# Taking the last fourteen gathers of a max pass one by one, on one Trainium2 core

## Chip, cores and metric

The kernel runs on one core of one Trainium2 chip. The metric is the device time of one execution in microseconds. The kernel before takes 8508.87 us (median of three runs, 8494.25 to 8510.06).

## The reference, cut to what matters

A graph of 3125 nodes with 32 features and 100000 edges goes through four message passing layers. The change lies in the second one, which makes ten max passes:

```python
def step(f, _):
    up = jnp.maximum(f[edge_dst] - f[edge_src], 0.0) * sqrt_w
    inf_norm = jax.ops.segment_max(up, edge_src, num_segments=n)
    inf_norm = jnp.maximum(inf_norm, 0.0)
    return (f + inf_norm, None)
out, _ = jax.lax.scan(step, signal, None, length=itr)   # itr = 10
```

For each node the largest weighted rise over its edges is found, and added to the node's features. A pass needs all features that the pass ahead of it made.

## The kernel before

The edges are sorted beforehand into 125 buckets: five groups of destination nodes (g, 0 to 4) by 25 blocks of 128 source nodes (h, 0 to 24). A pass is one round of the loop at L1345, and goes through 58 steps. In each, TensorE finds the features of both ends of 2048 edges by one-hot matmuls (L1435, L1446) and forms their difference (L1458), ScalarE moves the parts out of PSUM (L1494), and VectorE weighs (L1517), takes a running maximum along the edges (L1523) and turns it (L1532); the result is stored to `best_dram`. VectorE also writes the one-hots of two steps ahead (`make_hot`, L1310), those of the next pass's first two steps among them (L1552 to L1554).

GpSimd collects the results. For each bucket, in the fixed order `BUCKET_ORDER` (by the step in which a bucket is expected to end), it waits until that step's results are stored, and gathers 128 rows of 32 numbers, one per node of the block, with an indirect DMA (L1398) into `group_best[:, g, h, :]`. Each of the five groups has one semaphore, `ends_in[g]`.

The end of a pass is VectorE's (L1545 to L1560). It first forms what crosses from one quarter of the edges to the next (L1548, L1551), then writes the ten one-hots, and then, group by group:

```python
for g in LAST_ENDS:
    dve.wait_ge(ends_in[g], 16 * HI)
    link(V.tensor_tensor(cross_best[:, :, :], cross_best[:, :, :], group_best[:, g, :, :], ALU.max))
link(V.tensor_tensor(rows[:, :, :], rows[:, :, :], cross_best[:, :, :], ALU.add))
split_rows(link, rows)
```

`split_rows` (L203 to L210) is four instructions, which split the fp32 features into three bf16 parts (`parts`) for the matmuls of the next pass. Each of these ten instructions covers all 25 blocks, 800 numbers on each of 128 partitions. `link` (L165) ends each instruction with an increment of a semaphore and has VectorE wait for it, so that an instruction starts only when the one ahead of it has written its result. Behind this stands the barrier of all engines at the end of a phase (L151 to L158), and only then can the next pass begin.

Of the kernel before, what the change touches and what calls it, by code (L numbers as in the profile page):

```python
# [25 lines left out]
ALU, ACT, AX = mybir.AluOpType, mybir.ActivationFunctionType, mybir.AxisListType  # L26
# [3 lines left out]
HI = -(-N // P)  # L30
# [30 lines left out]
DST_GROUPS = HI // DST_BLOCKS  # L61
# [21 lines left out]


BUCKET_ORDER = sorted(range(BUCKETS), key=expected_step)
LAST_ENDS = sorted(range(DST_GROUPS), key=lambda g: max(BUCKET_ORDER.index(i) for i in range(g * HI, (g + 1) * HI)))


KEPT_SUBS = tuple(range(1, STEP_SUBS, 2))
# [25 lines left out]
def program(nc, x, src, dst, edge_weight, conv_w, conv_b, wc, bg, W1, b1, W2, b2, W3, b3, W4, b4, out):  # L115
# [55 lines left out]
    with ctx:  # L171
        def sb(name, shape, dt=F32, stack=ctx):
            return stack.enter_context(nc.sbuf_tensor(name, shape, dt))
# [11 lines left out]
        best_row = sb("best_row", [P, BUCKETS], U32)  # L185
# [6 lines left out]
        rows = sb("rows", [P, HI, D])  # L192
# [10 lines left out]
        def split_rows(link, of, cols=slice(0, HI)):  # L203

            left, of = spare[:, cols, :], of[:, cols, :]
            V = nc.vector
            link(V.tensor_copy(parts[:, cols, 0, :], of))
            link(V.tensor_tensor(left, of, parts[:, cols, 0, :], ALU.subtract))
            link(V.tensor_copy(parts[:, cols, 1, :], left))
            link(V.tensor_tensor(parts[:, cols, 2, :], left, parts[:, cols, 1, :], ALU.subtract))  # L210
# [135 lines left out]
        with ExitStack() as own:  # L346
# [134 lines left out]
            ends_in = [sb(f"ends_in{o}", [P, EF], I32, own) for o in range(2)]  # L481
# [786 lines left out]
        with ExitStack() as own:  # L1268
# [8 lines left out]
            group_best = sb("group_best", [P, DST_GROUPS, HI, D], F32, own)  # L1277
            cross_best = sb("cross_best", [P, HI, D], F32, own)
# [18 lines left out]
            def index_loads(j):  # L1297
                return len([i for i in range(1, j + 1) if i % 2 == j % 2])
# [46 lines left out]
            with nc.Fori(0, 10):  # L1345
                with phase("vec", "index_in0", "index_in1", "source_in0", "source_in1", "factor_in0", "factor_in1", "factor_in2",
                           "hot_ready", "tile_done", "tile_moved", "sum_done", "risen_ready", "best_ready", "turned_ready",
                           "stored0", "stored1", "stored2", "landed", "complete", "picked", "ends_in0", "ends_in1", "ends_in2", "ends_in3", "ends_in4") as (
                        block, vec, index_in0, index_in1, source_in0, source_in1, factor_in0, factor_in1, factor_in2,
                        hot_ready, tile_done, tile_moved, sum_done, risen_ready, best_ready, turned_ready,  # L1350
                        stored0, stored1, stored2, landed, complete, picked, ends_in0, ends_in1, ends_in2, ends_in3, ends_in4):
                    index_in, source_in = (index_in0, index_in1), (source_in0, source_in1)
                    factor_in, stored = (factor_in0, factor_in1, factor_in2), (stored0, stored1, stored2)
                    ends_in = (ends_in0, ends_in1, ends_in2, ends_in3, ends_in4)
                    LAST1 = STEPS1 - 1

                    @block.sync
                    def _(sp):
# [6 lines left out]
                        for k in range(STEPS1 + 2):  # L1365
# [8 lines left out]
                            if k >= 2:  # L1374
                                c = k - 2
                                sp.wait_ge(turned_ready, c + 1)
                                if c:
                                    pass_landed(c - 1)
                        pass_landed(LAST1)
                        sp.wait_ge(tile_done, TILES)  # L1380
# [10 lines left out]
                    @block.gpsimd  # L1391
                    def _(pool):
                        for i in BUCKET_ORDER:
                            steps_of = pool.value_load(bucket_steps[0:1, i:i + 1], min_val=1, max_val=STEPS1)
                            pool.wait_ge(landed, steps_of)
                            pool.sem_inc(complete, 1)
                            g, h = divmod(i, HI)
                            pool.indirect_dma_start(group_best[:, g, h, :], None, best_dram,  # L1398
                                                    bass.IndirectOffsetOnAxis(ap=best_row[:, i:i + 1], axis=0)).then_inc(ends_in[g], 16)
                        for g in range(DST_GROUPS):  # L1400
                            pool.wait_ge(ends_in[g], 16 * HI)

                    @block.tensor
                    def _(pe):
# [60 lines left out]
                        for k in range(STEPS1):  # L1465
                            for q in range(QUADS):
                                blocks = gather(k, q, blocks)
                                if q == 1 and k:
                                    sum_up(k - 1)
                        sum_up(LAST1)  # L1470
                        pe.wait_ge(turned_ready, STEPS1)
                        for q in range(QUADS - 1):
                            last = nc.tensor.matmul(rise[STEPS1 % 2][:, q * D:(q + 1) * D], pick[:, q, :], best_out[LAST1 % 3][:, TILE - D:TILE], start=True, stop=True)
                        last.then_inc(picked, 1)
# [23 lines left out]
                    @block.vector  # L1498
                    def _(dve):
                        link = chain(dve, vec)  # L1500
                        V = nc.vector

                        def hot_block(k, b):
                            if not AHEAD <= k < STEPS1 + AHEAD:
                                return
                            if not b:
                                dve.wait_ge(index_in[k // 2 % 2], 16 * index_loads(k // 2))
                                dve.wait_ge(tile_done, (k - 1) * QUADS)
                            make_hot(k, b, hot_ready)

                        def rise_by_weight(c):
                            if c < 0:
                                return
                            dve.wait_ge(sum_done, c + 1)
                            if c >= AHEAD:
                                dve.wait_ge(factor_in[c % 3], 16 * loads_before(c))
                            V.scalar_tensor_tensor(risen[:, :], rise[c % 2][:, :], 0.0, factor[c % 3][:, :], ALU.max, ALU.mult).then_inc(risen_ready, 1)  # L1517

                        def scan_best(c):
                            if c < 0:  # L1520
                                return
                            dve.wait_ge(risen_ready, c + 1)
                            V.tensor_tensor_scan(best[c % 2][:, :], joined[:, c, :], risen[:, :], best[(c - 1) % 2][:, TILE - 1:TILE] if c else 0.0,  # L1523
                                                 ALU.mult, ALU.max).then_inc(best_ready, 1)

                        def turn_best(c):
                            if c < 0:
                                return
                            if c >= 3:
                                dve.wait_ge(stored[c % 3], 16 * (c // 3))  # L1530
                            dve.wait_ge(best_ready, c + 1)
                            V.transpose(best_out[c % 3][:, :], best[c % 2][:, :]).then_inc(turned_ready, 1)  # L1532

                        for k in range(STEPS1 + 2):
                            for b in range(3 if k < STEPS1 else 0):
                                hot_block(k, b)
                            rise_by_weight(k - 2)
                            if k < STEPS1:
                                hot_block(k, 3)
                            scan_best(k - 2)  # L1540
                            if k < STEPS1:
                                hot_block(k, 4)
                            turn_best(k - 2)

                        dve.wait_ge(picked, 1)  # L1545
                        for q in range(QUADS - 1):
                            to = spare if q else cross_best
                            link(V.tensor_tensor(to[:, :, :], crossing[:, q, :].unsqueeze(2).broadcast_to([P, HI, D]),  # L1548
                                                 rise[STEPS1 % 2][:, q * D:(q + 1) * D].unsqueeze(1).broadcast_to([P, HI, D]), ALU.mult))
                            if q:  # L1550
                                link(V.tensor_tensor(cross_best[:, :, :], cross_best[:, :, :], spare[:, :, :], ALU.max))  # L1551
                        for k in range(STEPS1, STEPS1 + AHEAD):  # L1552
                            for b in range(DST_BLOCKS):
                                hot_block(k, b)  # L1554

                        for g in LAST_ENDS:
                            dve.wait_ge(ends_in[g], 16 * HI)
                            link(V.tensor_tensor(cross_best[:, :, :], cross_best[:, :, :], group_best[:, g, :, :], ALU.max))
                        link(V.tensor_tensor(rows[:, :, :], rows[:, :, :], cross_best[:, :, :], ALU.add))
                        split_rows(link, rows)  # L1560

        marks.close()

# [616 lines left out]
```

## Time and profile before

| | |
|---|---|
| median of three runs | 8508.87 us |
| the profiled execution | 8506.44 us |
| its span, first to last instruction | 8504.7 us |
| ten max passes, each | about 414 us |
| VectorE busy, share of the span | 76% |
| TensorE busy, share of the span | 71% |
| GpSimd's gathers of the passes (L1398) | 1250, mean 1140 ns |

The span and the profiled execution are of the same run; they differ by 1.7 us, which lie around the first and the last instruction. Busy shares are averages over stages that are bound by different things; the change concerns some 17 us at the end of each pass, in which TensorE does nothing. In a timeline a row is a start, a duration, the engine, the line, the operation with its operands, and in brackets how long the engine was idle ahead of it and what released it. Where a row says x2 or x3, neighbouring instructions of one line are merged into it.

### The profile page before, as it was taken

What the parts mean: (1) busy time and instruction counts of PE and PEld (TensorE: products, weight loads), DVE (VectorE), ACT (ScalarE), POOL (GpSimd) and SP (SyncE); (2) the same over time, 40 slices, a digit from 0 to 9 for tenths busy, and PEclk for the clock granted to TensorE, in tenths of its full rate; (3) what the DMA queues carried; (4) which work ended last, traced back from release to release, by engine and by line L of the source; (5) the groups of instructions that cost most, each with busy time, mean ns of one, the idle gap of its engine ahead of it and who ended that gap; (6) DMA issues with size and microseconds to landing.
All of it is one profiled execution on the core that took longest, in us unless ns stands there. A gap on an engine that the chain in (4) does not pass through costs nothing. (4 is left out here: it accounts for less than half of the span.)

```text
span 8504.7 us, 138530 instructions
## 1 busy us (share of the span) xinstructions
PE 6055.5 (71%) x41452; PEld 3077.4 (36%) x41922; DVE 6443.4 (76%) x10345; ACT 3453.5 (41%) x4321; POOL 3270.3 (38%) x2943
## 2 busy tenths in 40 slices
PE   2111248548897979797979797979698989566665
PEld 2100224224343434343434343434354545333332
DVE  8868867438888979898989897879797979644443
ACT  0000002115565656565656565656344434233333
POOL 0017877762333333333324242324100000377775
PEclk9999999769999999999999999999899999777777
DMA  2000039537676767676767676767576767311110
GB/s 94 3 15 1 5 103 308 158 102 236 219 239 215 243 205 246 206 251 204 249 208 249 208 249 205 245 203 255 190 290 225 293 224 291 110 22 29 26 29 25
DMA packets 480539, 1462.17 MB, mean 172 GB/s; under 512 B 109553, under 2 KB 145049, under 8 KB 412582
## 3 DMA queue, kind: packets, MB, share of 16 engines
q1 hardware_dynamic: 228800, 1119.91, 38.2%
q10 hardware_dynamic: 157440, 298.89, 9.8%
q0 software_dynamic: 93568, 33.84, 2.8%
q8 instruction: 432, 7.08, 0.3%
q14 instruction: 299, 2.45, 0.1%
HBM read 1160.35 MB, written 292.22 MB: 171 GB/s over the span
## 5 line engine op out<-in xcount | busy, mean ns | idle before, releaser
L1435 PE MATMUL acc<-dst_hot,parts 128*128 128x512 bf16 x11130 | 2830.8, 381 | 442.6 <-issue 379.9
L1494 ACT ACTIVATE parts_out<-acc 96x1024 bf16<-96x1024 f32 x2320 | 2364.6, 1019 | 1759.3 <-PE acc L1446 1755.5
L1398 POOL DMA_INDIRECT group_best<-best_dram,best_row x1250 | 1425.6, 1140 | 2709.0 <-SPq L1361 2415.5
L1310 DVE TENSOR_SCALAR dst_hot<-dst_rows,node_f 128x2048 bf16<-128x2048 int16 x2910 | 2053.1, 740 | 169.8 <-PE acc L1446 135.6
L1435 PEld LDWEIGHTS acc<-dst_hot,parts 128*128 x11600 | 1048.9, 97 | 1609.3 <-issue 669.7
L914 POOL DMA_INDIRECT gathered<-table_dram,source_index x719 | 826.1, 1149 | 1515.5 <-POOLq L158 1296.7
L309 POOL DMA_INDIRECT got<-edges_dram,record_index x928 | 988.6, 1065 | 839.7 <-DVEq L777 548.9
L1446 PE MATMUL acc<-source,parts 128*128 128x128 bf16 x9280 | 909.0, 221 | 100.7 <-DMA source<-source_dram 97.9
L1446 PEld LDWEIGHTS acc<-source,parts 128*128 x9280 | 624.1, 98 | 735.9 <-issue 314.1
L1523 DVE TENSOR_TENSOR_SCAN best<-joined,best,risen 128x512 f32<-128x512 uint8 x570 | 728.1, 1277 | 0.7
L1517 DVE SCALAR_TENSOR_TENSOR risen<-rise,factor 128x512 f32<-128x512 f32 x580 | 401.1, 692 | 356.3 <-PE rise L1458 295.0
L1768 ACT ACTIVATE found<-rows_found 128x384 bf16<-128x384 f32 x696 | 341.0, 490 | 609.5 <-PE rows_found L1705 609.5
L1723 PE MATMUL sums_by_dst<-dst_hots,edge_message 128*96 128x512 bf16 x1392 | 546.7, 393 | 17.1 <-DVE dst_hots L1798 2.9
L1723 PE MATMUL sums_by_dst<-dst_kept_in,edge_message 128*96 128x512 bf16 x1392 | 552.8, 397 | 0.4
L1798 DVE TENSOR_SCALAR dst_hots<-node_row,dst_col 128x640 bf16<-128x640 int16 x1392 | 486.3, 382 | 31.4 <-PE sums_by_dst L1724 1.5
L600 PE MATMUL hist<-one_high,one_low 125*128 125x125 bf16 (+1 forms) x1600 | 165.1, 297 | 357.4 <-DVEq L684 357.4
L380 PE MATMUL turned<-identity,ping 128*128 128x128 f32 x224 | 55.1, 427 | 511.5 <-DVEq L420 511.5
L1532 DVE STREAM_TRANSPOSE best_out<-best 128x512 f32<-128x512 f32 x580 | 407.8, 703 | 2.1
L1200 ACT ACTIVATE found_first<-rows_found_first 128x384 bf16<-128x384 f32 x232 | 113.7, 490 | 599.0 <-PE rows_found_first L1148 592.5
L1962 PE MATMUL ps<-identity,message 128*128 128x128 f32 x418 | 84.7, 336 | 376.6 <-DVEq L2112 289.7
L386 ACT ACTIVATE ping<-turned 128x1024 f32<-128x1024 f32 x28 | 28.6, 1023 | 785.6 <-PE turned L380 785.6
L1160 PE MATMUL sums_first<-dst_hots_first,found_first 128*96 128x512 bf16 x464 | 198.4, 428 | 206.3 <-DVE dst_hots_first L1249 205.8
(376 smaller groups left out, 7935.9 us busy)
## 6 DMA issues: line engine op xcount, KB each, us to landing
dst_rows<-step_dst_dram SPq DMA_DIRECT2D x291, 1024.0 KB, 4.5
source<-source_dram SPq DMA_DIRECT2D x291, 1024.0 KB, 7.4
dst_kept_in<-dst_hot_dram SPq DMA_DIRECT2D x174, 1280.0 KB, 5.5
best_dram<-best_out ACTq DMA_DIRECT2D x580, 256.0 KB
factor<-step_weight_dram ACTq DMA_DIRECT2D x560, 256.0 KB
sources<-source_dram SPq DMA_DIRECT2D x174, 512.0 KB, 6.5
dst_hot_dram<-dst_kept SPq DMA_DIRECT2D x58, 1280.0 KB, 5.5
src_rows<-step_src_dram SPq DMA_DIRECT2D x58, 512.0 KB
```

What stands on the lines that cost most here:

```text
L309: pool.indirect_dma_start(got[:, n, :], None, edges_dram, bass.IndirectOffsetOnAxis(ap=record_index[:, n:n + 1], axis=0)).then_inc(got_in, 16)
L914: pool.indirect_dma_start(gathered[k % 2][:, t, :], None, table_dram, bass.IndirectOffsetOnAxis(ap=source_index[:, at:at + 1], axis=0)).th ...
L1310: nc.vector.tensor_scalar(hot[k % 2][b][:, :], index_rows[k // 2 % 2][:, k % 2, :], node_f[:, b:b + 1], None, ALU.is_equal).then_inc(hot_r ...
L1398: pool.indirect_dma_start(group_best[:, g, h, :], None, best_dram, bass.IndirectOffsetOnAxis(ap=best_row[:, i:i + 1], axis=0)).then_inc(en ...
L1435: nc.tensor.matmul(acc[n % 3][:, 0:TILE], blocks[b], hot[k % 2][b][:, q * TILE:(q + 1) * TILE], start=(b == 0), stop=(b == DST_BLOCKS - 1))
L1446: last = nc.tensor.matmul(acc[n % 3][:, TILE + j * P:TILE + (j + 1) * P], blocks[DST_BLOCKS + j], source[k // 2 % 2][:, k % 2, at:at + P], ...
L1494: act.activation(moved[n % (2 * QUADS)][:, :], acc[n % 3][0:SPLIT, :], ACT.Copy).then_inc(tile_moved, 1)
L1517: V.scalar_tensor_tensor(risen[:, :], rise[c % 2][:, :], 0.0, factor[c % 3][:, :], ALU.max, ALU.mult).then_inc(risen_ready, 1)
L1523: V.tensor_tensor_scan(best[c % 2][:, :], joined[:, c, :], risen[:, :], best[(c - 1) % 2][:, TILE - 1:TILE] if c else 0.0, ALU.mult, ALU.m ...
L1532: V.transpose(best_out[c % 3][:, :], best[c % 2][:, :]).then_inc(turned_ready, 1)
L1723: nc.tensor.matmul(to[0], message[c % 2][:, i, :], one_hot[:, 0:BANK], start=False, stop=False)
L1798: V.tensor_scalar(dst_hot[n % HOTS2][:, :], node_row[:, :], dst_col[:, s:s + 1], None, ALU.is_equal).then_inc(hot_ready, 1)
```

## The change

The last fourteen buckets of `BUCKET_ORDER` become "late": each has a semaphore of its own (`late_in0` to `late_in13`), on which its gather reports in place of its group's. They belong to groups 1 to 4 and to fourteen different node blocks (0 to 3, 5 to 9, 15 to 18, 24), so that each late block has one late bucket. VectorE's end of a pass now goes in three parts. First come the maxima over what is not late, group by group, in stretches of neighbouring blocks; then the sum and split of the eleven blocks that have no late bucket; then, for each late bucket in order, a wait, its maximum, and the sum and split of its block. The fourteen gathers are the same as before and are issued in the same order.

```diff
-LAST_ENDS = sorted(range(DST_GROUPS), key=lambda g: max(BUCKET_ORDER.index(i) for i in range(g * HI, (g + 1) * HI)))
+LATE = 14
+LATE_BUCKETS = BUCKET_ORDER[-LATE:]
+LATE_NODES = sorted({i % HI for i in LATE_BUCKETS})
+
+
+def early_of(g):
+    return [h for h in range(HI) if g * HI + h not in LATE_BUCKETS]
+
+
+def stretches(blocks):
+    firsts = [h for h in blocks if h - 1 not in blocks]
+    return [slice(h, next(e for e in range(h, HI + 1) if e not in blocks)) for h in firsts]
+
+
+LAST_ENDS = sorted(range(DST_GROUPS), key=lambda g: max(BUCKET_ORDER.index(g * HI + h) for h in early_of(g)))
...
+                            done = late_in[LATE_BUCKETS.index(i)] if i in LATE_BUCKETS else ends_in[g]
                             pool.indirect_dma_start(group_best[:, g, h, :], None, best_dram,
-                                                    bass.IndirectOffsetOnAxis(ap=best_row[:, i:i + 1], axis=0)).then_inc(ends_in[g], 16)
+                                                    bass.IndirectOffsetOnAxis(ap=best_row[:, i:i + 1], axis=0)).then_inc(done, 16)
                         for g in range(DST_GROUPS):
-                            pool.wait_ge(ends_in[g], 16 * HI)
+                            pool.wait_ge(ends_in[g], 16 * len(early_of(g)))
+                        for sem in late_in:
+                            pool.wait_ge(sem, 16)
...
                         for g in LAST_ENDS:
-                            dve.wait_ge(ends_in[g], 16 * HI)
-                            link(V.tensor_tensor(cross_best[:, :, :], cross_best[:, :, :], group_best[:, g, :, :], ALU.max))
-                        link(V.tensor_tensor(rows[:, :, :], rows[:, :, :], cross_best[:, :, :], ALU.add))
-                        split_rows(link, rows)
+                            dve.wait_ge(ends_in[g], 16 * len(early_of(g)))
+                            for some in stretches(early_of(g)):
+                                link(V.tensor_tensor(cross_best[:, some, :], cross_best[:, some, :], group_best[:, g, some, :], ALU.max))
+                        for some in stretches([h for h in range(HI) if h not in LATE_NODES]):
+                            link(V.tensor_tensor(rows[:, some, :], rows[:, some, :], cross_best[:, some, :], ALU.add))
+                            split_rows(link, rows, some)
+                        for n, i in enumerate(LATE_BUCKETS):
+                            g, h = divmod(i, HI)
+                            some = slice(h, h + 1)
+                            dve.wait_ge(late_in[n], 16)
+                            link(V.tensor_tensor(cross_best[:, some, :], cross_best[:, some, :], group_best[:, g, some, :], ALU.max))
+                            if all(later % HI != h for later in LATE_BUCKETS[n + 1:]):
+                                link(V.tensor_tensor(rows[:, some, :], rows[:, some, :], cross_best[:, some, :], ALU.add))
+                                split_rows(link, rows, some)
```

The order of the instructions on VectorE (DVE) at the end of a pass, before, from the last one-hot to the end of the pass; `vec` is the semaphore of `link`:

```order
L1310 TENSOR_SCALAR dst_hot_4<-dst_rows,node_f 128x2048
L1558 TENSOR_TENSOR cross_best<-cross_best,group_best 128x800 [waits ends_in0]
L1558 TENSOR_TENSOR cross_best<-cross_best,group_best 128x800 [waits ends_in3,vec]
L1558 TENSOR_TENSOR cross_best<-cross_best,group_best 128x800 [waits ends_in1,vec]
L1558 TENSOR_TENSOR cross_best<-cross_best,group_best 128x800 [waits ends_in2,vec]
L1558 TENSOR_TENSOR cross_best<-cross_best,group_best 128x800 [waits ends_in4,vec]
L1559 TENSOR_TENSOR rows<-rows,cross_best 128x800 [waits vec]
L207 CAST parts<-rows 128x25x32 [waits vec]
L208 TENSOR_TENSOR spare<-rows,parts 128x800 [waits vec]
L209 CAST parts<-spare 128x25x32 [waits vec]
L210 TENSOR_TENSOR parts<-spare,parts 128x25x32 [waits vec]
```

Ten instructions of 800 numbers, three of which (groups 1, 2 and 4) wait for gathers of the last fourteen.

The same place in the changed kernel, first part, on VectorE, with the maxima over what is not late and the first stretch of blocks without a late bucket (L1581, L221 to L224, the former L1559 and L207 to L210):

```order
L1579 TENSOR_TENSOR cross_best<-cross_best,group_best 128x672 [waits ends_in4]
L1579 TENSOR_TENSOR cross_best<-cross_best,group_best 128x800 [waits ends_in0,vec]
L1579 TENSOR_TENSOR cross_best<-cross_best,group_best 128x160 [waits ends_in1,vec]
L1579 TENSOR_TENSOR cross_best<-cross_best,group_best 128x480 [waits vec]
L1579 TENSOR_TENSOR cross_best<-cross_best,group_best 128x480 [waits ends_in2,vec]
L1579 TENSOR_TENSOR cross_best<-cross_best,group_best 128x192 [waits vec]
L1579 TENSOR_TENSOR cross_best<-cross_best,group_best 128x768 [waits ends_in3,vec]
L1581 TENSOR_TENSOR rows<-rows,cross_best 128x32 [waits vec]
L221 CAST parts<-rows 128x32 [waits vec]
L222 TENSOR_TENSOR spare<-rows,parts 128x32 [waits vec]
L223 CAST parts<-spare 128x32 [waits vec]
L224 TENSOR_TENSOR parts<-spare,parts 128x32 [waits vec]
```

Seven maxima stand where there were five, and the five instructions of sum and split come three times, the second and third time with five blocks (160 numbers) each.

Behind them on VectorE stands the third part, of which the first late bucket and the beginning of the second are shown:

```order
L1587 TENSOR_TENSOR cross_best<-cross_best,group_best 128x32 [waits late_in0,vec]
L1589 TENSOR_TENSOR rows<-rows,cross_best 128x32 [waits vec]
L221 CAST parts<-rows 128x32 [waits vec]
L222 TENSOR_TENSOR spare<-rows,parts 128x32 [waits vec]
L223 CAST parts<-spare 128x32 [waits vec]
L224 TENSOR_TENSOR parts<-spare,parts 128x32 [waits vec]
L1587 TENSOR_TENSOR cross_best<-cross_best,group_best 128x32 [waits late_in1,vec]
```

These six instructions of 32 numbers come fourteen times, so that a pass ends with 7 + 15 + 84 = 106 linked instructions in place of ten.

## Rows read from the trace of the kernel before

**Rows 1.** The profile's page: span, then busy time of each engine.

```profile
span 8504.7 us, 138530 instructions
PE 6055.5 (71%) x41452; PEld 3077.4 (36%) x41922; DVE 6443.4 (76%) x10345; ACT 3453.5 (41%) x4321; POOL 3270.3 (38%) x2943
```

**Rows 2.** Timeline of the end of the first pass, VectorE and TensorE.

```profile
2317.55 6.72 DVE L1310 TENSOR_SCALAR dst_hot<-dst_rows,node_f 128x2048 bf16<-128x2048 int16 x10
2324.19 2.00 DVE L1558 TENSOR_TENSOR cross_best<-cross_best,group_best 128x800 f32<-128x800 f32 x2
2333.01 2.02 DVE L1558 TENSOR_TENSOR cross_best<-cross_best,group_best 128x800 f32<-128x800 f32 x2 [6.81 <-DMA group_best<-best_dram,best_row]
2335.40 0.99 DVE L1558 TENSOR_TENSOR cross_best<-cross_best,group_best 128x800 f32<-128x800 f32 x1 [0.37 <-DMA group_best<-best_dram,best_row]
2336.42 0.99 DVE L1559 TENSOR_TENSOR rows<-rows,cross_best 128x800 f32<-128x800 f32 x1
2337.45 0.99 DVE L207 CAST parts<-rows 128x800 bf16<-128x800 f32 x1
...
2340.51 0.99 DVE L210 TENSOR_TENSOR parts<-spare,parts 128x800 bf16<-128x800 f32 x1
2347.99 1.91 PE L1435 MATMUL acc<-dst_hot,parts 128*128 128x512 bf16 x4 [35.60 <-issue]
```

**Rows 3.** Timeline of GpSimd in the same stretch: four of its last fifteen gathers.

```profile
2307.92 0.94 POOL L1398 DMA_INDIRECT group_best<-best_dram,best_row  x1 [0.30 <-issue]
2309.17 1.61 POOL L1398 DMA_INDIRECT group_best<-best_dram,best_row  x1 [0.30 <-issue]
...
2327.32 0.94 POOL L1398 DMA_INDIRECT group_best<-best_dram,best_row  x1 [0.30 <-issue]
...
2329.81 0.94 POOL L1398 DMA_INDIRECT group_best<-best_dram,best_row  x1 [0.30 <-issue]
```

**Rows 4.** Line L1558 in all ten passes: instructions, and idle time ahead of them.

```profile
L1558 DVE TENSOR_TENSOR cross_best<-cross_best,group_best x50: 971/992/993, 2324.2 to 6060.4; 128x800 f32<-128x800 f32 x50
  DMA group_best<-best_dram,best_row: 71.9, 19
```

**Rows 5.** Timeline of VectorE, end of the last pass: first and last of the ten.

```profile
6049.09 2.00 DVE L1558 TENSOR_TENSOR cross_best<-cross_best,group_best 128x800 f32<-128x800 f32 x2
...
6065.57 0.99 DVE L210 TENSOR_TENSOR parts<-spare,parts 128x800 bf16<-128x800 f32 x1
```

**Rows 6.** Timeline of VectorE in the third layer: linked instructions of 160 numbers.

```profile
6490.08 0.32 DVE L207 CAST parts<-gate 128x160 bf16<-128x160 f32 x1
6490.43 0.33 DVE L208 TENSOR_TENSOR spare<-gate,parts 128x160 f32<-128x160 f32 x1
6490.79 0.32 DVE L209 CAST parts<-spare 128x160 bf16<-128x160 f32 x1
6491.15 0.33 DVE L210 TENSOR_TENSOR parts<-spare,parts 128x160 bf16<-128x160 f32 x1
```

**Rows 7.** Timeline of VectorE near the start: unlinked pair L278, small linked instructions.

```profile
20.98 0.99 DVE L278 TENSOR_TENSOR keys<-keys,edge_id 125x800 int32<-125x800 int32 x1
21.89 0.99 DVE L278 TENSOR_TENSOR keys<-keys,src_id 125x800 int32<-125x800 int32 x1
...
28.07 0.58 DVE L286 CAST sum_parts<-identity 32x32 bf16<-32x32 f32 x3
28.69 0.17 DVE L287 TENSOR_SCALAR minus_parts<-sum_parts 96x32 bf16<-96x32 bf16 x1
```

**Rows 8.** Groups of VectorE by line: instructions of 32 numbers (mean ns behind busy us).

```profile
L958 DVE TENSOR_TENSOR fix<-fix,ps 128x32 f32<-128x32 f32 x1 | 0.2, 188 | 7.1 <-DMA fix<-scan_dram,fix_row 7.1
L662 DVE COPY tmp<-full 128x32 f32<-128x32 f32 x1 | 0.3, 251 | 0.0
```

**Rows 9.** Lines L151, L158 and L1557, 2300 to 2350 us (min/median/max ns).

```profile
L151 POOLq DRAIN  x1: 3412/3412/3412, 2335.6 to 2335.6; - x1
L158 POOLq EVENT_SEMAPHORE_RANGE_CLEAR  x1: 173/173/173, 2342.3 to 2342.3; - x1
L1557 DVEq EVENT_SEMAPHORE  x4: 21/21/21, 2317.9 to 2335.3; - x4
```

**Rows 10.** Stretches: busy us of PE, PEld, DVE, ACT, POOL; granted clock, DMA share, GB/s.

```profile
2312.00:2348.00 36.00, 0.40 (x3) 0.41 (x4) 21.48 (x25) 0.00 (x0) 13.69 (x13) 0.50 0.30 98
2348.00:2351.60 3.60, 3.60 (x14) 1.66 (x15) 0.00 (x0) 1.02 (x1) 0.00 (x0) 0.61 0.99 368
1936.50:1941.20 4.70, 4.61 (x17) 2.11 (x18) 0.00 (x0) 1.02 (x1) 0.00 (x0) 0.50 1.00 413
```

More of the change, by code:

```diff
@@ L1347, in program @@
                            "hot_ready", "tile_done", "tile_moved", "sum_done", "risen_ready", "best_ready", "turned_ready",
-                           "stored0", "stored1", "stored2", "landed", "complete", "picked", "ends_in0", "ends_in1", "ends_in2", "ends_in3", "ends_in4") as (
+                           "stored0", "stored1", "stored2", "landed", "complete", "picked", "ends_in0", "ends_in1", "ends_in2", "ends_in3", "ends_in4",
+                           "late_in0", "late_in1", "late_in2", "late_in3", "late_in4", "late_in5", "late_in6", "late_in7", "late_in8", "late_in9", "late_in10", "late_in11", "late_in12", "late_in13") as (
                         block, vec, index_in0, index_in1, source_in0, source_in1, factor_in0, factor_in1, factor_in2,
                         hot_ready, tile_done, tile_moved, sum_done, risen_ready, best_ready, turned_ready,
-                        stored0, stored1, stored2, landed, complete, picked, ends_in0, ends_in1, ends_in2, ends_in3, ends_in4):
+                        stored0, stored1, stored2, landed, complete, picked, ends_in0, ends_in1, ends_in2, ends_in3, ends_in4,
+                        late_in0, late_in1, late_in2, late_in3, late_in4, late_in5, late_in6, late_in7, late_in8, late_in9, late_in10, late_in11, late_in12, late_in13):
                     index_in, source_in = (index_in0, index_in1), (source_in0, source_in1)
@@ L1354, in program @@
                     ends_in = (ends_in0, ends_in1, ends_in2, ends_in3, ends_in4)
+                    late_in = (late_in0, late_in1, late_in2, late_in3, late_in4, late_in5, late_in6, late_in7, late_in8, late_in9, late_in10, late_in11, late_in12, late_in13)
                     LAST1 = STEPS1 - 1
```

## Prediction

> **What bounds it now.** The page says first that no engine is full: VectorE is busy for 76% of the span and TensorE for 71% [rows 1]. So I went to the stage that the change touches. The timeline of the first pass's end shows VectorE writing ten one-hots until 2324.2 us, doing two maxima, standing idle for 6.81 us until a gather lands, doing two more, waiting 0.37 us, and then doing the last maximum, the sum and the four splits back to back until 2340.51 + 0.99 = 2341.50 [rows 2]. TensorE's first matmul of the next pass comes at 2347.99, 35.60 us after its last work. Those 6.5 us behind VectorE are the barrier and the start of the loop; every engine waits for VectorE there, so each microsecond on VectorE's tail is a microsecond of the kernel, ten times.
>
> The gathers explain the idle time. The last one is issued from 2329.81 to 2330.75 [rows 3], and the maximum of its group starts at 2335.40: 4.65 us to land. The third last ends at 2328.26 and releases VectorE at 2333.01, 4.75 us. Over all ten passes this idle time is 71.9 us [rows 4], 7.19 us a pass: the most that filling the wait could return.
>
> VectorE's tail, from the first maximum to the end of the last split, is 17.31 us in the first pass [rows 2] and 6066.56 - 6049.09 = 17.47 us in the last [rows 5]. The first one without its 7.18 us of waiting is 10.13 us of work; with the mean wait, 17.32 us a pass. That is what the new tail is held against.
>
> **What the change costs, part by part.** The work is cut into 106 instructions, so the price of a small linked one decides. Linked instructions of 800 numbers start 2337.45 - 2336.42 = 1.03 us apart [rows 2]; by the merged rows it is 1.02. Those of 160 numbers start 1.07 / 3 = 0.357 us apart [rows 6]. The 640 numbers between them cost 0.667 us, 1.042 ns each, which leaves 1.024 - 0.833 = 0.190 us that every linked instruction pays whatever its size. At 32 numbers that gives 0.223 us. The trace has it nearly directly: one maximum-like instruction of 128x32 lasts 188 ns [rows 8], and with the gap of 0.03 us that the long ones show is 0.22 us. For the cast to bf16 the nearest row is three linked casts of 32x32 in 28.69 - 28.07 = 0.62 us, 0.207 us each [rows 7]. I take 0.223 us for a two-operand instruction of 32 numbers and 0.207 us for a cast.
>
> - Early maxima, seven instructions with 3552 numbers in all: 7 x 0.190 + 3552 x 1.042 ns = 5.03 us. No wait stands in them: the last early bucket is the gather at 2307.92 [rows 3], and with 4.75 us to land it is there at 2313.6, long before 2324.19.
> - Eleven blocks without a late bucket: two stretches of five blocks, 10 x 0.357 = 3.57 us, and one of a single block, 3 x 0.223 + 2 x 0.207 = 1.08 us; together 4.65 us. Up to here VectorE is busy 9.68 us, until 2333.87. This fills the former wait.
> - Late buckets: 4 x 0.223 + 2 x 0.207 = 1.306 us each, fourteen times 18.28 us. VectorE reaches late bucket n at 2333.87 + 1.306 n. The first late gather has landed by then (issued 2309.17), and the last is reached at 2350.85, where it landed at 2335.40. So none of the fourteen waits should stop VectorE; the bound has changed from the landing to the number of instructions.
> - The waits themselves: a second wait of an instruction is a separate entry of VectorE's queue, 21 ns [rows 9]. Before, the gap between maxima that have one is no larger than elsewhere, so I take nothing; the bound is 14 x 0.021 = 0.3 us a pass.
> - GpSimd waits for fourteen more semaphores behind its last gather. It does so while VectorE works, and its drain of 3.41 us ends at 2339.0 [rows 9], now far ahead of VectorE's end. Were VectorE quick, this drain would be the next thing late.
> - The clear of the phase's semaphores takes 173 ns on the barrier's path [rows 9]; for 40 of them instead of 26 I add 0.1 us a pass, with nothing and 0.2 us as bounds. Loads of SyncE are not moved.
> - TensorE's idle stretch grows. Its granted clock reads 0.50 while idle and starts the pass there [rows 10], 1.2 of 2.4 GHz; the first 3.6 us of the second pass had 0.61, and the first 4.7 us of the first pass, after a different wait, 0.50. It is at the lower level either way, so I add nothing, and allow 0.9 us a pass up or down, the difference of the two starts of a pass.
>
> **The sum.** 5.03 + 4.65 + 18.28 - 0.03 (no gap behind the last) = 27.93 us in place of 17.32 us: 10.6 us a pass, 106 us in ten, and 1 us for the clears. On the profiled execution's own time, 8506.44 us, that is 8614 us. That execution lies 2.4 us under the median of the runs shown, which is less than I can resolve. Less than 0.2%, 17 us, could not be told from no change here.
>
> The Trainium skill ("Perfetto Trace Analysis", section on optimizing Scalar/DVE operations) holds that breaking up instructions may let work finish sooner where Vector is not saturated but causes bubbles on other engines. By that rule this change would gain up to the wait that is filled, 7.19 us a pass. The rows speak against it here: 96 more instructions at 0.190 us are 18.2 us.
>
> **Rivals.** *The fixed part is hidden.* If small instructions overlapped, they would pay less. Two instructions of 800 that are not linked start 0.91 us apart [rows 7], 0.077 us above their 0.833 us of numbers. All 106 handle 8000 numbers, 8.33 us, so the tail would be 8.33 + 106 x 0.077 = 16.5 us: 0.8 us less a pass, 8499 us, no change. The point from which it decides is (17.32 - 8.33) / 106 = 0.085 us. Against it: all 106 are linked, and three rows of linked instructions agree on about 0.19 us.
>
> *The wait is filled and the pass ends earlier.* With a fixed part near 0.06 us the tail would be 8.33 + 106 x 0.06 = 14.7 us, ending at 2338.9, where GpSimd's drain ends too (2339.0): 2.5 us less a pass, 8481 us, faster. The Trainium skill ("VectorE: DVE Perf Modes", the TRN2 errata section) gives 58 cycles plus one per number for such an instruction, which would be an estimate of 0.060 us for the fixed part and lead to this case. The measured durations do not bear it out: that formula makes 891 ns of 800 numbers, where the rows have 990 ns.
>
> *Small instructions are dearer.* One copy of 128x32 took 251 ns [rows 8]. With 0.251 + 0.03 us for each of the 84 the tail would be 33.3 us, 16 us more a pass: 8667 us. For it: a dense stream of 84 so short instructions occurs nowhere in the trace. Against it: the other rows lie near 190 ns, and that copy may read another memory.
>
> **How the numbers follow.** My forecast, 8614 us, gets 0.90; dearer instructions 0.05; a hidden fixed part 0.03; a filled wait 0.02. The lower bound of a linked instruction is its fixed part, 0.190 us: 84 of them make 16.0 us, a tail of 25.6 us, +83 us, 8590 us. The upper end goes to 0.25 us for each, the copy's own duration: 21.0 us, a tail of 30.7 us, +134 us, and 9 us for the clock: 8649 us. The range 8590 to 8649 us leaves out the two cases without loss and most of the dearer one. So: faster 0.02, same 0.03, slower 0.95.
>
> **What would show it.** In the profile of the changed kernel: no idle time ahead of the maxima (71.9 us before); 840 instructions of 32 numbers for the late buckets at about 0.19 us each, starting 0.21 to 0.22 us apart; the tail 28 us from the first maximum to the last split; GpSimd's last gather and its drain long over when VectorE ends; TensorE's idle stretch about 46 us instead of 35.6 us. I am wrong if the small instructions start less than 0.1 us apart, if a late wait still stops VectorE, or if the next pass starts sooner behind VectorE's end.

## The result, and the profile after

The changed kernel is slower: 8626.98 us (median of six runs, 8605.60 to 8629.73) against 8505.97 us, a ratio of 1.0139 with an interval of 1.0126 to 1.0152, that is 107 to 129 us more. Measured a second time (below) the ratio was 1.0120, 1.0105 to 1.0135.

The page of the changed kernel, to be held against [rows 1]:

```profile
span 8639.5 us, 139739 instructions
PE 6049.8 (70%) x41452; PEld 3076.6 (36%) x41922; DVE 6588.9 (76%) x11305; ACT 3453.4 (40%) x4321; POOL 3269.2 (38%) x2943
```

VectorE has 960 instructions more, 96 in each pass, and is busy for 145.5 us more; nothing else has grown. The timeline of VectorE and TensorE at the end of the first pass shows where, against [rows 2]:

```profile
2321.01 6.72 DVE L1324 TENSOR_SCALAR dst_hot<-dst_rows,node_f 128x2048 bf16<-128x2048 int16 x10
2327.65 5.06 DVE L1579 TENSOR_TENSOR cross_best<-cross_best,group_best 128x672 f32<-128x672 f32 x7
2332.74 0.19 DVE L1581 TENSOR_TENSOR rows<-rows,cross_best 128x32 f32<-128x32 f32 x1
...
2337.44 0.19 DVE L1587 TENSOR_TENSOR cross_best<-cross_best,group_best 128x32 f32<-128x32 f32 x1
2337.66 0.19 DVE L1589 TENSOR_TENSOR rows<-rows,cross_best 128x32 f32<-128x32 f32 x1
2337.89 0.18 DVE L221 CAST parts<-rows 128x32 bf16<-128x32 f32 x1
2338.10 0.19 DVE L222 TENSOR_TENSOR spare<-rows,parts 128x32 f32<-128x32 f32 x1
2338.33 0.18 DVE L223 CAST parts<-spare 128x32 bf16<-128x32 f32 x1
2338.54 0.19 DVE L224 TENSOR_TENSOR parts<-spare,parts 128x32 bf16<-128x32 f32 x1
2338.77 0.19 DVE L1587 TENSOR_TENSOR cross_best<-cross_best,group_best 128x32 f32<-128x32 f32 x1
...
2355.88 0.19 DVE L224 TENSOR_TENSOR parts<-spare,parts 128x32 bf16<-128x32 f32 x1
2362.68 1.88 PE L1455 MATMUL acc<-dst_hot,parts 128*128 128x512 bf16 x4 [46.83 <-issue]
```

The idle time of 6.81 us is gone, no row of the tail has a bracket. What stands in its place is the long row of small instructions: the late buckets begin at 2337.44 and come 1.33 us apart, fourteen of them until 2356.07. The tail is 2356.07 - 2327.65 = 28.42 us where it was 17.31, and TensorE's idle stretch has grown from 35.60 to 46.83 us. All ten tails of this profile are between 28.42 and 28.5 us long, since nothing in them waits.

That no late wait stops VectorE is read from the line of the late maxima, against [rows 4]. It has 140 instructions, and nothing stands under the words on idle time:

```profile
L1587 DVE TENSOR_TENSOR cross_best<-cross_best,group_best x140: 191/191/193, 2337.4 to 6204.5; 128x32 f32<-128x32 f32 x140
its engine sat idle before it (us, times) until:
who waited for it (us, times):
```

GpSimd's timeline has the last gather of the first pass here:

```profile
2333.83 0.94 POOL L1416 DMA_INDIRECT group_best<-best_dram,best_row  x1 [0.30 <-issue]
```

The instructions of GpSimd behind it at the barrier, and VectorE's entries for the late waits, against [rows 9]:

```profile
L165 POOLq COMPARE_BRANCH  x1: 33/33/33, 2339.3 to 2339.3; - x1
L165 POOLq DRAIN  x1: 3412/3412/3412, 2339.4 to 2339.4; - x1
...
L172 POOLq EVENT_SEMAPHORE_RANGE_CLEAR  x1: 242/242/242, 2356.8 to 2356.8; - x1
...
L1586 DVEq EVENT_SEMAPHORE  x14: 21/21/21, 2337.1 to 2354.6; - x14
```

GpSimd is through with its waits at 2339.3, when VectorE has done one late bucket and part of the second, and its drain ends at 2342.8, 13 us ahead of VectorE. The clear has gone from 173 to 242 ns [rows 9].

### The profile page after: what moved, and what is told of

It reads as the page before. It is cut to its first block and busy times, and to the rows that moved or that the text cites. A ratio compares the mean times of both kernels' runs of the same rounds, so it can differ in the third digit from the quotient of the medians.

```text
span 8639.5 us, 139739 instructions
## 1 busy us (share of the span) xinstructions
PE 6049.8 (70%) x41452; PEld 3076.6 (36%) x41922; DVE 6588.9 (76%) x11305; ACT 3453.4 (40%) x4321; POOL 3269.2 (38%) x2943
```

## The experiments

Theory A is the prediction's: the tail is bound by the number of linked small instructions, and the fixed part is paid since each waits for the result of the one ahead. Theory B: the fixed part belongs to every instruction, linked or not. Theory C: the fourteen semaphores and waits cost the time. Theory D, of the later runs: the change lengthens the rest of a pass too. Each ratio is against the kernel before on the same chip; the tail is from the first maximum to the end of the last split, 17.37 us in the mean of ten for before and 28.4 us for the changed kernel.

**The same 84 instructions by stage.** Fourteen chains of six, each instruction waiting for the one of its own chain:

```diff
-                        for n, i in enumerate(LATE_BUCKETS):
...
+                        link.by_stage([[lambda n=n, i=i: late_max(n, i)] + sum_and_split(slice(i % HI, i % HI + 1))
+                                       for n, i in enumerate(LATE_BUCKETS)])
...
+        def by_stage(chains):
+            done = [0] * len(chains)
+            for s in range(max(len(c) for c in chains)):
+                for j, steps in enumerate(chains):
+                    if s < len(steps):
+                        if s:
+                            engine.wait_ge(sem, done[j])
+                        count[0] += 1
+                        done[j] = count[0]
+                        steps[s]().then_inc(sem, 1)
+            engine.wait_ge(sem, count[0])
```

> The same 84 small instructions of the late buckets, ordered by stage (fourteen maxima, fourteen sums, and so on), each waiting only for the instruction fourteen places ahead of it. Theory A, the fixed 0.19 us is paid because each instruction waits for the result of the one ahead: the small ones start about 0.11 us apart (0.077 us from the unlinked pair of rows 7, and 0.033 us of numbers), the 84 take 9.3 us in place of 18.6, the tail is 19.1 us, the time about 8534 us. Theory B, the fixed part belongs to each instruction whatever it waits for: still 0.22 us apart, tail 28.4 us, 8627 us. Theory C, it is the fourteen waits and semaphores that cost: the waits are all still there, 8627 us.

Measured: 8510.04 us, ratio 1.0010 (1.0001 to 1.0019). The timeline of VectorE, late part of the first pass:

```profile
2335.22 1.42 DVE L1608 TENSOR_TENSOR cross_best<-cross_best,group_best 128x32 f32<-128x32 f32 x13
2337.32 0.19 DVE L1608 TENSOR_TENSOR cross_best<-cross_best,group_best 128x32 f32<-128x32 f32 x1 [0.68 <-DMA group_best<-best_dram,best_row]
2337.43 1.51 DVE L1598 TENSOR_TENSOR rows<-rows,cross_best 128x32 f32<-128x32 f32 x14
2338.84 1.29 DVE L1599 CAST parts<-rows 128x32 bf16<-128x32 f32 x14
2340.04 1.53 DVE L1600 TENSOR_TENSOR spare<-rows,parts 128x32 f32<-128x32 f32 x14
2341.46 1.31 DVE L1601 CAST parts<-spare 128x32 bf16<-128x32 f32 x14
2342.64 1.54 DVE L1602 TENSOR_TENSOR parts<-spare,parts 128x32 bf16<-128x32 f32 x14
```

Fourteen sums take 2338.84 - 2337.43 = 1.41 us, 0.10 us each where they were 0.22 apart, and fourteen casts 1.20 us. One instruction still lasts about 0.19 us; they overlap. The wait for the last landing is back (0.68 us). The tail is 2344.18 - 2325.44 = 18.74 us. Theories B and C fall: same instructions, same late waits, and all but about 7 us of the loss (1 to 16 by the interval) are gone. Theory A's tail of 19.1 us was near; its 8534 us was 24 us too high, and does not follow from that tail, which is 1.7 us a pass over the one of before and makes about 8520 us.

**Fewer instructions, same waits.** The late maxima stay one by one, sum and split go over stretches of late blocks:

```diff
-                            if all(later % HI != h for later in LATE_BUCKETS[n + 1:]):
-                                link(V.tensor_tensor(rows[:, some, :], rows[:, some, :], cross_best[:, some, :], ALU.add))
-                                split_rows(link, rows, some)
+                        for some in stretches(LATE_NODES):
+                            link(V.tensor_tensor(rows[:, some, :], rows[:, some, :], cross_best[:, some, :], ALU.add))
+                            split_rows(link, rows, some)
```

> The fourteen waits and maxima stay one by one, but sum and split of the late blocks come in the four stretches that these blocks form (4, 5, 4 and 1 blocks): 34 linked instructions in place of 84. Theories A and B, the number of instructions is the cost: 14 x 0.223 + 2 x 5 x 0.323 + 5 x 0.357 + 1.1 = 9.2 us in place of 18.6, tail 19.0 us, about 8523 us. Theory C, the waits cost: near 8627 us.

Measured: 8515.33 us, ratio 1.0018 (1.0005 to 1.0031); the tail is 18.8 us in every pass. The fourteen linked maxima, from their timeline:

```profile
2336.38 3.14 DVE L1587 TENSOR_TENSOR cross_best<-cross_best,group_best 128x32 f32<-128x32 f32 x14
2339.55 0.29 DVE L1589 TENSOR_TENSOR rows<-rows,cross_best 128x128 f32<-128x128 f32 x1
2339.87 0.23 DVE L221 CAST parts<-rows 128x128 bf16<-128x128 f32 x1
```

3.17 us for fourteen is 0.226 us each, late waits included. The fifty linked maxima of the same size further down have no late wait and also come 0.226 us apart, so a late wait that is already met adds nothing that can be seen. Theory C falls here too; the 8523 us of the others lies in the interval (8507 to 8529 us).

**The semaphores alone.** VectorE does the ten instructions of before, each group's maximum behind its own and its late semaphores:

```diff
+                            for n, i in enumerate(LATE_BUCKETS):
+                                if i // HI == g:
+                                    dve.wait_ge(late_in[n], 16)
+                            link(V.tensor_tensor(cross_best[:, :, :], cross_best[:, :, :], group_best[:, g, :, :], ALU.max))
```

> The fourteen semaphores, the gathers that report on them, GpSimd's waits and the longer clear stay; VectorE waits for all of them, but in the ten instructions of the kernel before. Theories A and B: tail 17.4 us, 8507 us, at most 3 us more. Theory C, semaphores and waits cost: near 8627 us; if they carry only what the tail does not explain (about 10 us), 8516 us.

Measured: 8499.21 us, ratio 1.0002 (0.9991 to 1.0012). The tail is 17.3 us, and the next pass's first matmul comes 6.74 us behind it in the mean of nine, where it was 6.76. Semaphores, waits and the longer clear cost nothing that can be seen.

**The instructions alone.** The kernel before with fifty more:

```diff
+                        for _ in range(50):
+                            link(V.tensor_tensor(spare[:, 0:1, :], cross_best[:, 0:1, :], cross_best[:, 0:1, :], ALU.max))
                         link(V.tensor_tensor(rows[:, :, :], rows[:, :, :], cross_best[:, :, :], ALU.add))
```

> The kernel before with fifty linked maxima of 128x32 into scratch put behind the last group's maximum; nothing else differs. Theories A and B: 50 x 0.223 = 11.15 us a pass, tail 28.5 us, 8618 us if nothing else grows, 8627 us if the longer idle stretch of TensorE also makes the rest of a pass longer. Theory C, small instructions are not the cost: 8506 us.

Measured: 8610.76 us, ratio 1.0127 (1.0108 to 1.0145). They stand in the first pass's timeline as one row:

```profile
2344.77 11.26 DVE L1560 TENSOR_TENSOR spare<-cross_best 128x32 f32<-128x32 f32 x50
2356.07 0.99 DVE L1561 TENSOR_TENSOR rows<-rows,cross_best 128x800 f32<-128x800 f32 x1
```

0.226 us each, and 108 us in ten passes. Fifty linked small instructions whose result nothing uses reproduce the loss. None of them reads what another of them wrote: the spacing comes with the wait of `link`, without any result being passed on.

**The changed kernel again.**

> The changed kernel once more, on the chip of the three beside it. The tail, 28.42 us in all ten passes of its first profile, explains +111 us. Theory A: +108 to +115 us again, passes outside the tail as long as before (377 to 378 us from the end of a tail to the next crossing maximum). Theory D, the change also lengthens the rest of a pass (380.7 us in its first profile, in three passes 385): that stretch is over 380 us in the mean again, and the time +130 us.

Measured: 8612.26 us, ratio 1.0120 (1.0105 to 1.0135), +105 us. The stretch from TensorE's first matmul of a pass to VectorE's first crossing product (the former L1548), read from the timeline, is 377.5 us in the mean of nine, against 378.0 before; in the first profile of the changed kernel it was 380.7, with three passes at 385. These, and the 377 to 378 us of the expectation, begin at the first matmul and not at the end of the tail, from which it is 6 to 7 us more. The waits of the first profile, of a short pass (2785 to 3162 us) and of two of those three, have one row each for TensorE's idle time ahead of the source matmuls (us, times, longest):

```profile
PE acc L1466 <- DMA source<-source_dram: 12.4, 19, 1.3
...
PE acc L1466 <- DMA source<-source_dram: 19.4, 20, 1.9
...
PE acc L1466 <- DMA source<-source_dram: 22.0, 23, 1.9
```

Seven to ten microseconds more of waiting for source loads come and go from pass to pass; why these loads land later in some passes stays open. Theory D is not borne out: the same kernel ran without the longer stretch, and single long passes occur in this run (383.8 us) and in the kernel before (382.8 us) too. Whether such loads also lengthened the other executions of the first measurement, whose median lies 10 us over what the tail explains, no trace shows.

**Five late buckets, by stage.** `LATE = 5`, which makes 8 early maxima, four stretches of blocks by stage, five late maxima that don't wait for each other, and three stretches by stage:

```diff
-LATE = 14
+LATE = 5
...
-                        for some in stretches([h for h in range(HI) if h not in LATE_NODES]):
...
+                        link.by_stage([sum_and_split(some) for some in stretches([h for h in range(HI) if h not in LATE_NODES])])
...
+                        link.by_stage([sum_and_split(some) for some in stretches(LATE_NODES)])
```

> Five late buckets in place of fourteen, and sums and splits by stage (each instruction waits for its own stretch of blocks alone). Theory A: early maxima 5.5 us, twenty instructions of four stretches 4.9 us, until 2334.6 on the first pass's clock of before; last landing 2335.4, then a small maximum and 15 instructions 2.2 us: VectorE ends at 2337.6, 3.9 us earlier than before. GpSimd's drain, which ended at 2339.0, is then the last: 2.8 us less a pass, 8475 us. If that drain is not on the path, 8464 us. Theory B: the early part takes 12.7 us, the late one 4.8, the tail 17.5 us, 8505 us.

Measured: 8481.41 us, ratio 0.9967 (0.9954 to 0.9980): faster than both kernels. Timeline of VectorE in the first pass:

```profile
2340.90 0.50 DVE L1610 TENSOR_TENSOR cross_best<-cross_best,group_best 128x32 f32<-128x32 f32 x4
2342.17 0.19 DVE L1610 TENSOR_TENSOR cross_best<-cross_best,group_best 128x32 f32<-128x32 f32 x1 [0.77 <-DMA group_best<-best_dram,best_row]
...
2343.73 0.46 DVE L1603 TENSOR_TENSOR parts<-spare,parts 128x64 bf16<-128x64 f32 x3
```

The drains of GpSimd and VectorE ahead of the barrier:

```profile
L165 POOLq DRAIN  x1: 3412/3412/3412, 2342.4 to 2342.4; - x1
...
L165 DVEq DRAIN  x1: 17/17/17, 2344.4 to 2344.4; - x1
```

VectorE waits for the last landing and ends 2.0 us behind it, a tail of 13.0 us. But GpSimd's drain lasts until 2345.8, 1.4 us past VectorE's: the next pass's first matmul comes 7.4 to 8.2 us behind VectorE's end, where it was 6.3 to 7.2. Theory B's tail of 17.5 us falls; Theory A's 8475 us, with the drain on the path, lies in the interval (8468 to 8490 us).

**The same without GpSimd's own waits.** The loops that wait for `ends_in` and `late_in` on GpSimd are left out; VectorE's waits for the same semaphores stand ahead of the barrier:

```diff
-                        for g in range(DST_GROUPS):
-                            pool.wait_ge(ends_in[g], 16 * len(early_of(g)))
-                        for sem in late_in:
-                            pool.wait_ge(sem, 16)
```

> As the one ahead, without GpSimd's own waits at the end of a pass; VectorE waits for every one of the same semaphores, and the barrier stands behind it. If the drain has a fixed length and bounds the kernel ahead, it now begins some 4.6 us earlier and VectorE is last: 3.9 us less a pass than before, 8464 us. If the drain itself lasts until the transfers have landed, the time is that of the kernel ahead, 8475 us.

Measured: 8473.20 us, ratio 0.9955 (0.9942 to 0.9968). The same two drains in the first pass:

```profile
L165 POOLq DRAIN  x1: 10747/10747/10747, 2328.2 to 2328.2; - x1
...
L165 DVEq DRAIN  x1: 17/17/17, 2339.5 to 2339.5; - x1
```

The drain has no fixed length: it now spans the last gathers and their landing, and ends at 2338.9, 0.6 us ahead of VectorE. In all ten passes it ends 1.7 us behind the start of the last late maximum, where it was 3.6 to 3.7 us in the kernel ahead. VectorE is last again, and the gap to TensorE is back at 6.2 to 7.1 us. Neither of the two cases expected had this whole: the drain has no fixed length, yet it no longer bounds the pass; both times lie in the interval (8458 to 8480 us). The intervals of the two ratios overlap; that this is faster than the kernel ahead of it rests on the traces, in which TensorE's idle stretch is 31.9 us in the mean of nine, 32.7 in the kernel ahead and 35.9 in the kernel before.

**Five late buckets, linked.** The changed kernel with `LATE = 5` and nothing else:

> The changed kernel with five late buckets in place of fourteen, every instruction still linked: 8 + 20 + 30 = 58 linked instructions. Theory A: 5.5 + 20 x 0.190 + 3.33 = 12.7 us, then 30 x 0.22 = 6.6 us, tail 19.3 us, 2.0 us more a pass than before, 8522 us. A theory that waiting for the late buckets one by one is itself worth the landing time: under 8500 us.

Measured: 8517.00 us, ratio 1.0008 (0.9998 to 1.0018), tail 18.85 us in every pass. That time cannot be told from the one of before; the tail can. Fewer late buckets shorten it from 28.4 to 18.85 us, which is still over the 17.37 us of before. The order by stage, with ten instructions fewer, takes another 5.7 us off, to 13.1 us, and only the two kernels with five late buckets by stage win.

## Why the prediction held, and where it was off

- **The bound.** VectorE's tail sets the start of the next pass. It did: 11.1 us more tail, and 46.83 - 35.60 = 11.2 us more idle time of TensorE.
- **The early part.** 5.03 + 4.65 = 9.68 us were forecast, 2337.44 - 2327.65 = 9.79 us came, without a wait. Group 3 has a late bucket too, the second of the fourteen, so four of the ten instructions of before waited for late gathers, and not three; that one stopped nothing, as the group's maximum starts with no wait in [rows 2].
- **The late part** was mis-sized a little: 18.28 us forecast, 2356.07 - 2337.44 = 18.63 us measured. The larger part of it is the cast: 0.207 us was taken from the 32x32 casts [rows 7], and behind a cast of 128x32 the next instruction starts 0.216 us later; behind the others it is 0.226 us, for 0.223. A bucket then takes 4 x 0.2256 + 2 x 0.2159 = 1.334 us where 1.306 was forecast, and fourteen of them, without the last gap, 18.64 us. The waits cost nothing, as taken.
- **Clears.** 0.1 us a pass was added, 0.07 us measured. TensorE's clock: in the first 3.6 us of the second pass's matmuls the granted clock was 0.50, the lower level (1.2 GHz), where it was 0.61 before [rows 10], and 12 matmuls stand in that stretch in place of 14. In the whole of a pass this does not show: 377.5 us from first matmul to crossing product in the second measurement, 378.0 before.
- **The sum.** 106 us for the tail should have been 111 us, which gives 8618 us on the profiled execution's time. The first measurement, +121 us, lies above that and the second, +105 us, below; both intervals hold 111 us. That the second time, 8612 us, falls so near the 8614 us forecast is partly luck, since the forecast's tail was 5 us short.
- **The rival of the hidden fixed part** was wrong for this kernel for the reason given, the links. Its price was near: 0.077 us and 0.033 us were forecast for an instruction that waits for nothing fresh, and 0.10 us measured by stage. The Trainium skill's 58 cycles ("VectorE: DVE Perf Modes", the TRN2 errata section), an estimate of 0.060 us, are near the 0.101 - 0.033 = 0.068 us that the sums by stage show from one start to the next, and far from the 0.19 us of linked ones: here the formula fits instructions that overlap, and gives too low a price for a chain. (Its estimate for 800 numbers is 894 ns, not the 891 ns of the prediction, and the argument stands with either.)
- **The rival of the filled wait** named GpSimd's drain as the next thing late. That was borne out with five late buckets by stage. The Trainium skill's rule that breaking up instructions may let work finish sooner ("Perfetto Trace Analysis", section on optimizing Scalar/DVE operations) held there and not in the change. By these runs it turns on whether the fixed parts of the added pieces stay below the wait of 7.2 us: 96 linked pieces more (18.2 us) and 48 linked pieces more (9.1 us) lengthened the tail, while 38 more, most of them by stage, shortened it.

## What to carry to other kernels

Before a wait is filled by cutting work into pieces, multiply the pieces by the time from one start to the next of a small instruction in the same kind of chain, here 0.22 us, and hold the product against the wait. If the pieces are independent, order them by stage, so that each waits for something finished long ago: the same 84 instructions went from 18.6 to about 9 us. Cut off only what really lands late, and look at what the barrier waits for next.

## What the runs showed of the hardware beyond that

Casts of four blocks, in the run with fewer instructions, were quicker than the other instructions of their size: 0.23 us of 128x128 against 0.29 us for the sum, while casts of five blocks took 0.32 us like all others. The Trainium skill ("VectorE: DVE Perf Modes", section on what auto-detection checks) lets a one-source instruction go at double rate where the outermost dimensions are even or equal on both sides; a cast here reads one run of numbers and writes as many runs as it has blocks, so four blocks are even on both sides and five are not, which agrees with the trace, and so do the casts of 25 blocks at 0.99 us [rows 2].

GpSimd's drain at the end of a pass took 3.412 to 3.418 us in the kernels that wait for the last gather ahead of it, and 10.7 to 12.1 us where it begins before the last gathers are through; what it does in that time no run here shows.
